# A new order of the instructions of all four engines behind the last unit of a fused two-layer kernel

### Which function is being tuned?

```python
x = x + _layernorm(_L0_attn_ref(_layernorm(x), ...))      # x: 8 sequences x 256 tokens x 512
x = x + _layernorm(_L0_ffn_ref(_layernorm(x), ...))
...
# _L0_attn_ref: 4 layers on h = x @ Win.T + bin (64 wide): convolution and feed-forward, then layernorm and @ Wout.T
# _L0_ffn_ref:
query = hidden_states @ Wq.T
rq = query @ Wr.T
rk = aux_keys @ Wr.T
router_scores = jnp.einsum('bsr,nr->bsn', rq, rk) / np.sqrt(RDIM) + log_rel
top_scores, top_idx = jax.lax.top_k(router_scores, K)     # 8 of 128 slots
sel_keys = aux_keys[top_idx]
attn = jnp.einsum('bsd,bskd->bsk', query, sel_keys) / np.sqrt(BOT) + log_rel[top_idx]
w = jax.nn.softmax(attn, axis=-1)
sel_vals = aux_values[top_idx]
aux_out = jnp.einsum('bsk,bskh->bsh', w, sel_vals)
aux_out = aux_out @ Wvd.T @ Wvu.T
u = _uncertainty(hidden_states, ...)    # log1p(var) over its mean on all tokens, and a small gelu network
u_norm = jnp.clip((u - TAU_LOW) / (TAU_HIGH - TAU_LOW), 0.0, 1.0)
gate = jax.nn.sigmoid(gate_w1 * u_norm + gate_bias)
gate = jnp.where(gate < EARLY_EXIT, 0.0, gate)
return hidden_states + gate[..., None] * aux_out
```

### Which lines change?

Each engine's list of calls behind the last unit is put in another order. On POOL `carried` and `mix_constants` move back. On ACT the first `gelu` calls come earlier, between the `scaled` pairs. On DVE `project`, `unscore` and `learned` are interleaved anew, `learned(4)` to `learned(7)` no longer stand between `select(1)` and `gate_sum`, and `sigmoid_gate` and `factors` stand behind one more `select` each. On PE `scores(0)` comes ahead of `turn1(UNITS + 3)`, `mean_sum` stands ahead of `turn_q(5)` and `scores(3)`, and `turn_e` and `turn_f` move. `project_x` gets a wait on `e2`, and `keep_busy` reads the constant `M` in place of `XT`. There are 7 `keep_busy` matmuls in either kernel.

```diff
@@ -496,29 +496,29 @@
                     pool.wait_ge(mf_set, 1)
                     pool.memset(MF[:, :, ZD:ZD + 2], float(VOCAB) ** -0.5).then_inc(mf_set, 1)
             cross(0)
+            rho(0)
             cross(1)
-            rho(0)
+            norm(UNITS + 2, ss1, rs1)
             first_rstd(0)
-            norm(UNITS + 2, ss1, rs1)
-            carried(0)
             rho(1)
             cross(2)
             first_rstd(1)
             rho(2)
+            carried(0)
             norm(UNITS + 3, ss1, rs1)
             first_rstd(2)
+            carried(1)
             cross(3)
             rho(3)
-            carried(1)
             carried(2)
             first_rstd(3)
             gate_variance()
             gate_log()
-            mix_constants()
             gate_ratio()
             gate_sum()
             gate_learned()
             gate_level()
+            mix_constants()
             gate()
             mix(0)
             mix(1)
@@ -744,78 +744,78 @@
             last_z(UNITS + 1)
             square(UNITS + 2, (a2, UNITS - 1), sq1)
             z_out(UNITS - 1)
+            scaled(0)
+            scaled(1)
+            last_z(UNITS + 2)
             silu2(UNITS - 1, 0)
             silu2(UNITS - 1, 1)
-            last_z(UNITS + 2)
-            scaled(0)
-            scaled(1)
+            gelu(0)
             x_out(12)
+            gelu(1)
+            square(UNITS + 3, (a2, UNITS), sq1)
             scaled(2)
             scaled(3)
-            square(UNITS + 3, (a2, UNITS), sq1)
-            gelu(0)
+            gelu(2)
             x_out(13)
+            qt_out(0)
+            x_out(14)
+            gelu(3)
             scaled(4)
             scaled(5)
-            gelu(1)
-            qt_out(0)
-            x_out(14)
+            gelu(4)
+            last_z(UNITS + 3)
+            x_out(15)
             scaled(6)
             scaled(7)
-            gelu(2)
-            gelu(3)
-            last_z(UNITS + 3)
-            x_out(15)
             scaled(8)
             scaled(9)
-            gelu(4)
             qt_out(1)
             qt_out(2)
             scaled(10)
             scaled(11)
-            qt_out(3)
             gelu(5)
             scaled(12)
             scaled(13)
-            qt_out(4)
+            qt_out(3)
             gelu(6)
-            qt_out(5)
             gelu(7)
             log_variance()
+            qt_out(4)
             exps(0)
-            exps(1)
+            qt_out(5)
             learned_exp()
             e_out(0)
-            exps(2)
+            exps(1)
+            scaled(14)
+            scaled(15)
             y_out(0)
             e_out(1)
+            qt_out(6)
+            exps(2)
+            y_out(1)
             gate_exp()
-            qt_out(6)
-            scaled(14)
-            scaled(15)
-            y_out(1)
+            exps(3)
             e_out(2)
-            exps(3)
+            exps(4)
...
@@ -1214,81 +1214,81 @@
                                          op0=ALU.mult, op1=ALU.add).then_inc(out_ready, 1)
 
             scale_last(UNITS + 1)
+            gram_products(0)
             scale(UNITS - 1, rs2, z2)
-            gram_products(0)
             gram_sums(0)
+            sum_squares(UNITS + 2, sq1, ss1)
+            project(0)
             gram_products(1)
+            scale_last(UNITS + 2)
             first_variance(0)
-            project(0)
             gram_sums(1)
-            sum_squares(UNITS + 2, sq1, ss1)
-            scale_last(UNITS + 2)
+            first_variance(1)
+            unscore(0)
             project(1)
-            first_variance(1)
+            unscore(1)
             project(2)
-            unscore(0)
             gram_products(2)
+            gram_sums(2)
             sum_squares(UNITS + 3, sq1, ss1)
-            gram_sums(2)
             learned(0)
+            learned(1)
+            unscore(2)
             project(3)
-            unscore(1)
+            learned(2)
+            first_variance(2)
             scale_last(UNITS + 3)
-            unscore(2)
-            first_variance(2)
             unscore(3)
             project(4)
             unscore(4)
-            learned(1)
-            learned(2)
             learned(3)
+            select(0)
+            learned(4)
             gram_products(3)
             gram_sums(3)
-            select(0)
             project(5)
+            unscore(5)
             project(6)
             first_variance(3)
-            unscore(5)
+            learned(5)
             project(7)
             unscore(6)
             unscore(7)
+            learned(6)
             log_inverse()
+            learned(7)
             select(1)
-            learned(4)
-            learned(5)
-            learned(6)
-            learned(7)
             gate_sum()
             select(2)
             gate_mean()
             sigmoid_level()
             select(3)
-            sigmoid_gate()
             dots(0)
             select(4)
+            sigmoid_gate()
             dots(1)
             select(5)
             dots(2)
+            select(6)
             factors(0)
             dots(3)
-            select(6)
+            select(7)
             dots(4)
             finish(0)
+            factors(1)
+            dots(5)
             finish(1)
-            factors(1)
             finish(2)
-            select(7)
-            dots(5)
+            dots(6)
             finish(3)
+            dots(7)
             finish(4)
-            dots(6)
+            factors(2)
             finish(5)
-            factors(2)
...
@@ -1341,6 +1341,8 @@
                     pe.wait_ge(xa_read, t)
                 if t > 4:
                     pe.wait_ge(late_read, LATE_OUTS[LATES - 1])
+                if t == 3 * GT:
+                    pe.wait_ge(e2, UNITS)
                 g, j = t // GT, t % GT
                 for c in range(VC):
                     last = pe.matmul(XBANK.get(t, LB)[:, 0:XW], XT[:, g, c, j * P:(j + 1) * P], M[:, c, PADS:MW], start=(c == 0),
@@ -1563,7 +1565,8 @@
             def keep_busy(n):
 
                 for i in range(n):
-                    pe.matmul(SPARE[:, :], ident[:, :], XT[:, 0, 0, :], start=True, stop=True)
+                    pe.matmul(SPARE[:, :], ident[:, :], M[:, :, :].rearrange("p c n -> p (c n)")[:, 0:VOCAB], start=True,
+                              stop=True)
 
             def mean_sum():
                 pe.wait_ge(gsum_in, 1)
@@ -1581,85 +1584,84 @@
             gram(0)
             turn1(UNITS + 1)
             project(UNITS - 2)
+            mixed(0)
             gram(1)
             turn2(UNITS - 1, 3 * GT)
-            mixed(0)
+            mixed(1)
+            turn1(UNITS + 2)
+            project_x(12)
             hidden(UNITS - 1)
-            mixed(1)
-            project_x(12)
             mixed(2)
-            turn1(UNITS + 2)
+            gram(2)
             project(UNITS - 1)
-            gram(2)
+            mixed(3)
             project_x(13)
+            mixed(4)
             turn_q(0)
-            mixed(3)
             project_x(14)
-            mixed(4)
+            scores(0)
             turn1(UNITS + 3)
             project_x(15)
             gram(3)
-            turn_q(1)
-            scores(0)
-            turn_q(2)
             mixed(5)
             mixed(6)
+            turn_q(1)
+            turn_q(2)
+            keep_busy(1)
+            mixed(7)
             turn_q(3)
-            keep_busy(1)
+            keep_busy(2)
             turn_q(4)
-            mixed(7)
-            turn_q(5)
-            keep_busy(1)
             scores(1)
             scores(2)
-            scores(3)
             keep_busy(3)
             mean_sum()
+            turn_q(5)
+            scores(3)
+            keep_busy(1)
             turn_e(0, 0)
             turn_q(6)
+            memory(0)
             scores(4)
-            keep_busy(1)
-            memory(0)
             turn_e(1, 0)
+            memory(1)
             scores(5)
-            memory(1)
-            keep_busy(1)
             turn_e(2, 0)
-            turn_q(7)
-            memory(2)
             scores(6)
             turn_e(3, 0)
+            memory(2)
+            turn_q(7)
             scores(7)
+            turn_e(4, 0)
             memory(3)
-            turn_e(4, 0)
-            turn_f(0, 5)
+            turn_e(5, 0)
+            turn_f(0, 6)
             memory(4)
-            turn_f(1, 5)
             output(0)
+            turn_f(1, 6)
             output(1)
-            turn_e(5, 2)
+            memory(5)
+            turn_e(6, 2)
             output(2)
-            memory(5)
-            turn_f(2, 6)
-            turn_e(6, 3)
+            turn_e(7, 2)
+            memory(6)
+            turn_f(2, 8)
             output(3)
+            memory(7)
             output(4)
-            turn_f(3, 7)
-            memory(6)
-            turn_e(7, 4)
+            turn_f(3, 8)
             output(5)
-            memory(7)
             output(6)
             turn_f(4, 8)
```

(59 more changed lines are left out.)

### What did one profiled run look like?

One profiled execution on the slowest core, in us unless ns is written; L12 is line 12 of the kernel. 1 busy time (PEld: TensorE's weight loads), 2 busy tenths in 40 slices (PEclk: granted clock), 3 DMA queues, 4 the chain that ended last, 5 costly groups with the idle time before them and its releaser, 6 DMA issues.

```text
span 208.3 us, 3676 instructions
## 1 busy us (share of the span) xinstructions
PE 182.2 (87%) x1210; PEld 147.4 (71%) x1210; DVE 152.3 (73%) x475; ACT 110.4 (53%) x280; POOL 83.8 (40%) x142
## 2 busy tenths in 40 slices
PE   0799879567999989899999999999996789897992
PEld 0799879447988778788989988989984345454430
DVE  6798979765687676775666686364999498798772
ACT  1661894944566557665646564535672935655110
POOL 4124552651444413444422444455535704454500
PEclk9999999999999999999999999999999699999998
DMA  5999980000000000000000000000000000004465
GB/s 166 374 403 407 420 322 1 5 0 0 2 5 0 0 3 0 0 3 0 0 0 3 0 0 3 0 0 5 2 0 0 0 3 2 0 14 166 179 233 218
DMA packets 5504, 15.30 MB, mean 73 GB/s; under 512 B 925, under 2 KB 1965, under 8 KB 4462
## 3 DMA queue, kind: packets, MB, share of 16 engines
q1 hardware_dynamic: 5486, 15.07, 19.1%
HBM read 10.87 MB, written 4.19 MB: 72 GB/s over the span
## 4 chain that ended last, share of the span: by engine, by line
PE 60%; DVE 19%; POOL 8%; ACT 5%; issue 5%; DMA 1%; SPq 0%; POOLq 0%; DVEq 0%; ACTq 0%
PE bank L1453 14%; PE bank L1346 8%; PE bank L1438 7%; PE bank L1410 5%; PE bank L1386 5%; POOL RS L354 4%; PE bank L1560 4%; PE bank L1398 3%; PE bank L1566 3%; DVE Z L980 2%; ACT XA L581 2%; PE bank L1495 2%; PE bank L1484 1%; DVE SS L974 1%; PE bank L1424 1%
## 5 line engine op out<-in xcount | busy, mean ns | idle before, releaser
L354 POOL TENSOR_TENSOR RS<-SS,nhalf 128x4 f32<-128x4 f32 x36 | 43.0, 1206 | 63.8 <-DVE SS L974 63.7
L974 DVE TENSOR_REDUCE SS<-SQ 128x4 f32<-128x260 f32 x36 | 15.1, 422 | 24.8 <-ACT SQ L623 24.0
L1453 PE MATMUL bank<-ffst,HD 128*128 128x128 f32 x256 | 31.2, 275 | 0.0
L1453 PEld LDWEIGHTS bank<-ffst,HD 128*128 128x128 f32 x256 | 29.9, 192 | 0.2
L1346 PE MATMUL bank<-M,XT 128*128 128x226 f32 x128 | 27.7, 361 | 0.0
L647 ACT ACTIVATE HD<-bank,b1r 128x512 f32<-128x512 f32 x32 | 20.2, 683 | 12.3 <-PE bank L1438 12.3
L1346 PEld LDWEIGHTS bank<-M,XT 128*128 128x128 f32 x128 | 23.3, 189 | 3.2 <-issue 3.0
L623 ACT ACTIVATE SQ<-bank 128x256 f32<-128x256 f32 x36 | 13.8, 383 | 16.7 <-PE bank L1453 10.7
L1013 DVE TENSOR_TENSOR_SCAN V<-cvst,U 128x514 f32<-128x514 f32 x16 | 19.5, 1219 | 0.0
L1386 PE MATMUL bank<-wcc,XT 128*128 128x128 f32 x128 | 17.2, 299 | 2.2 <-DMA XT<-in_xT 1.1
L628 ACT ACTIVATE Y<-bank,cvst 128x512 f32<-128x512 f32 x16 | 12.5, 780 | 12.0 <-PE bank L1398 12.0
(11 more groups left out here) (264 smaller groups left out, 337.3 us busy)
## 6 DMA issues: line engine op xcount, KB each, us to landing
XT<-in_xT SPq DMA_DIRECT2D x4, 1024.0 KB, 12.1
X<-in_x SPq DMA_DIRECT2D x4, 1024.0 KB, 14.0
out<-X SPq DMA_DIRECT2D x8, 512.0 KB, 2.8
w1r<-in_w1d SPq DMA_DIRECT2D x1, 516.0 KB, 11.9
lt<-in_late SPq DMA_DIRECT2D x1, 449.5 KB, 19.3
M<-in_mraw SPq DMA_DIRECT2D x1, 448.0 KB
w2r<-in_w2n SPq DMA_DIRECT2D x1, 256.0 KB, 7.0
winr<-in_win SPq DMA_DIRECT2D x1, 254.0 KB, 2.6
```

The source lines that it names most:

```text
L354: pool.tensor_tensor(RS[:, g, :], SS[:, g, :], nhalf[:, :], ALU.pow).then_inc(done, 1)
L974: dve.tensor_reduce(SS[:, g, :], SQ[:, g, :, :], AX.X, ALU.add).then_inc(done, 1)
L1453: last = pe.matmul(HK[g][:, j * P:(j + 1) * P], HD[:, u % 2, a, at:at + P], ffst[:, L, a * P:(a + 1) * P], start=False, stop=True, skip_gr ...
```

### What were the times without the change?

| | |
|---|---|
| time, median of 2 runs | 213.7 us (212.96 to 214.43) |
| the profiled execution: its own time, its span | 210.25 us, 208.3 us |
| PE busy over the span | 182.2 us (87%) |
| DVE busy | 152.3 us (73%) |
| ACT busy | 110.4 us (53%) |
| POOL busy | 83.8 us (40%) |
| chain that ended last, by engine | PE 60%, DVE 19%, POOL 8%, ACT 5%, issue 5% |

### What was expected?

DVE's work plus the waits in it was taken to bound the part behind the last unit. The gains summed to 1.3 + 0.9 = 2.2 us, for a forecast of 211.5 us, range 208.3 to 215.0.

### Faster or slower?

Faster: a run takes 2.1% less time than it did.

| | before | after |
|---|---|---|
| time, median | 212.16 us (10 runs) | 206.8 us (11 runs) |
| the profiled execution: its own time, its span | 210.25 us, 208.3 us | 204.94 us, 202.9 us |
| mean granted clock of PE in it | 0.988 | 1.00 |
| PE busy | 182.2 us (87%) | 180.7 us (89%) |
| DVE busy | 152.3 us (73%) | 152.2 us (75%) |

The ratio after to before is 0.9791, with a 95% interval of 0.9744 to 0.9838: the kernel became faster by 2.1%, or 4.4 us. That is beyond its interval, but on which side of 2% it lies is not settled. The ratio leaves out executions more than 1.5% above the fastest of the same kernel, so it is not the ratio of the two medians (5.4 us apart). DVE does the same 152 us of work; what went is its idle time.

A forecast was written before the change was run, and what follows sets the result against it.

The forecast's parts named there:

- What bounds the part: Behind the last unit: no engine is full, DVE comes nearest, so DVE's work plus the waits in it set the time.
- The first term: Second selection on DVE waits 2.2 us for scores, late on PE; calls spread ahead of it fill about 1.3 us.
- The gate's sum: Ready on DVE sooner, taken late by PE; turning the exponentials waits behind three more calls, so nothing was counted.
- the factors' wait: Batches' factors wait 1.4 us in all for GpSimd's mix; one more selection ahead of each first factor removes about 0.9 us.
- the outputs' wait: Wait of 3.0 us for outputs in the tail, where PE and DVE alternate; let stand, no gain counted.
- The way to the slower side: Last group's scaling on DVE behind more learned part: chain and gate start later, 2.2 us wait doubles, about 216 us.
- the lower clock: PE's granted clock falls to 0.73 from 160 to 165 us; no size was given.

### Why was the prediction wrong?

The forecast was that 1% comes off the time; it was 2.1%. The new order has three parts: its early half (up to DVE's second selection), its middle (from there to `dots(2)`: the calls around the gate's sum, and those between them on PE and ScalarE) and its tail (behind `dots(2)`). These are the lengths of two stretches in the runs, between the start of `gram(0)` on PE, of `dots(2)` on DVE and of the last `finish` on DVE, in us. The clock of PE fell inside them only in the first row:

| kernel | `gram(0)` to `dots(2)` | `dots(2)` to the last `finish` |
|---|---|---|
| before, clock fallen inside | 45.77 | 24.37 |
| old order with only the tail new | 44.28 | 22.94 |
| old order with one more matmul that nobody reads | 44.28 | 24.36 |
| only the early half new | 43.23 | 24.35 |
| new, tail put back | 41.84 | 24.41 |
| new | 41.85 | 22.93 |

**The main cause.** The order is worth 3.9 us, in three parts that add up: the early half 44.28 - 43.23 = 1.05 us, the middle 43.23 - 41.84 = 1.4 us, and the tail 24.37 - 22.93 = 1.4 us (the new kernel's two stretches against those of the old order at full clock: 68.6 - 64.8 = 3.9 us). Executions of the two kernels at the same mean clock say the same: spans of 208.3 to 208.6 us against 204.6 to 204.7 at 0.988, and of 210.3 to 210.6 against 206.5 at 0.979. The timed difference of 4.4 us (3.4 to 5.4, from the interval of the ratio) contains it. Nearly all of it is idle time of DVE, whose list is worked off in order: with the clock up, 8.6 us of idle time became 6.5 in the first stretch and 4.8 became 3.1 in the tail, 3.8 us together. The Trainium skill says so too, in "DVE: scalar operands, raw-bit mode, write accounting and state across instructions", section "Flops that outlive an instruction": the queue of DVE is one in-order queue. The run with PE's and ScalarE's old tail agrees: with the new order kept on DVE, it stood 5.7 us at three dots with finishes behind them.

**What bounds the part: right.** DVE's work plus its waits was said to set the time; its work stayed at 152 us, and the waits shrank.

**The first term, 1.3 us from the second selection's wait for its scores: near in size by luck.** The early half alone gained 1.05 us between the same marks, and the second selection came 1.06 us sooner behind `gram(0)` (29.37 against 30.43). But the wait of 2.2 us that the term was taken from held 1.5 us of a slower PE: with the old order and the clock at 1.00 it is 0.7 us. So no more than these 0.7 us can have come from it; the rest came from other waits of DVE. With the old order at full clock the waits were 1.9 us ahead of a group's products (L1066), 1.1 and 0.7 us for GpSimd's norms and 0.7 us for the scores; in the new kernel 0.8 us, none and 0.2 us, while 1.7 us for ScalarE's squares are new. Two of them, the 1.9 and the 0.7 us for a norm, lie ahead of 140 us, where the waits that the prediction went by begin. Here are the windows of just the stretch from `gram(0)` to `dots(2)`, first of the old order with only the tail new, then of the new kernel (from:to, length, then busy us of PE, weight loads, DVE, ScalarE and GpSimd, clock, DMA):

```profile
135.74:180.02 44.28, 39.79 (x242) 30.13 (x240) 35.71 (x159) 25.52 (x78) 22.16 (x49) 1.00 0.00 1
```

```profile
134.15:176.00 41.85, 40.05 (x240) 29.98 (x238) 35.35 (x160) 25.27 (x79) 22.38 (x49) 1.00 0.01 1
```

DVE is idle for 44.28 - 35.71 = 8.6 us in the one and 41.85 - 35.35 = 6.5 us in the other. And here is the tail, from `dots(2)` to the end of the last `finish`, first with the old tail put back into the new kernel, then of the new kernel:

```profile
179.20:204.36 25.16, 21.77 (x82) 10.51 (x82) 20.37 (x61) 8.23 (x31) 9.06 (x28) 1.00 0.38 143
```

```profile
176.00:199.68 23.68, 21.33 (x82) 10.73 (x82) 20.62 (x61) 8.10 (x31) 9.13 (x28) 1.00 0.41 152
```

DVE is idle for 25.16 - 20.37 = 4.8 us and for 23.68 - 20.62 = 3.1 us.

**The gate's sum, counted as nothing: this is the step that failed.** The prediction held that the sum is ready sooner but that turning the exponentials waits behind three more calls. It looked at PE's next call and not at DVE's list, in which the gate's mean stands ahead of the fourth selection. The learned part of four pairs used to stand between the second selection and the sum and covered PE's delay. Moved forward, it leaves DVE waiting there: with the early half alone, 1.22 us for PE's sum, which stands behind three matmuls that nobody reads, and 0.46 us for GpSimd, which works out constants first. The new middle, in which both stand out of the way, is 1.4 us shorter. PE's sum is one half of that: with `turn_q(5)` and `scores(3)` alone put back ahead of it in the new kernel the wait was 1.78 us, 1.0 us of it replaced another wait at `dots(0)`, and 0.76 us were lost. The other 0.6 us were not taken apart.

**The tail, 0.9 us from the factors' wait and nothing from the outputs' wait: under-sized.** The 1.4 us for GpSimd's mix went entirely, and the wait for the outputs, which was let stand, fell from 3.0 to 2.3 us. With the tail alone new, 24.37 us became 22.94: 1.4 us. That is less than the 2.1 us by which these waits shrank; DVE was busy for 0.25 us more (20.62 against 20.37) and had more small gaps. The longest of the waits for the outputs was 1.00 us before, at the sixth `finish`: PE came to its outputs only behind turning the last pair's exponentials, for which it had itself waited 0.68 us for ScalarE. The new tail turns them earlier, and the longest wait is 0.57 us, at the fourth `finish`. These are PE's wait and DVE's before, and DVE's after:

```profile
191.53 0.41 PE L1530 MATMUL bank<-ident,U 128*128 128x128 f32 x2 [0.68 <-ACT V L724]
...
192.84 0.75 DVE L1213 SCALAR_TENSOR_TENSOR X<-X,GX,bank 128x512 f32<-128x512 f32 x1 [1.00 <-PE bank L1560]
```

```profile
186.24 0.75 DVE L1213 SCALAR_TENSOR_TENSOR X<-X,GX,bank 128x512 f32<-128x512 f32 x1 [0.57 <-PE bank L1562]
```

At the very end the wait did stay, with 0.42 us ahead of each of the last two pairs of finishes in the new kernel. The last factors now start 7.5 us ahead of the last `finish` (191.45 of 198.93 us) and not 6.6 (197.73 of 204.37), and PE runs the last outputs without a gap. This is the timeline of PE in the new kernel:

```profile
191.68 1.10 PE L1562 MATMUL bank<-FM,V 128*128 128x512 f32 x2
192.61 0.38 PE L1553 MATMUL bank<-ident,F 128*128 128x128 f32 x2
192.88 1.95 PE L1562 MATMUL bank<-FM,V 128*128 128x512 f32 x4
194.67 0.38 PE L1553 MATMUL bank<-ident,F 128*128 128x128 f32 x2
194.91 3.98 PE L1562 MATMUL bank<-FM,V 128*128 128x512 f32 x8
```

and with the old tail put back into it, with a gap of 0.31 us that DVE's finish ends:

```profile
197.66 0.44 PE L1553 MATMUL bank<-ident,F 128*128 128x128 f32 x2
198.41 1.95 PE L1562 MATMUL bank<-FM,V 128*128 128x512 f32 x4 [0.31 <-DVE X L1213]
```

**The way to the slower side: did not come.** The last group's chain was to start later. `gram(3)` did start later, at 154.93 us against 153.65, yet the last `first_rstd` started at 159.76 against 160.57: from `rho(3)` on GpSimd to `first_variance(3)` on DVE it took 1.83 us (157.30 to 159.13) where it had taken 3.05 (156.90 to 159.95).

**Time.** 211.5 us was worked out from a median of 213.7 us of two runs; ten runs of the same kernel gave 212.16. That is 1.5 us of the miss, and 3.2 us (2.2 forecast, 5.4 between the medians) the rest. Of these the order is 3.9 - 2.2 = 1.7 us. The other 1.5 us are most likely the clock, which is not shown: its mean was 0.965 to 0.989 in 42 executions of the kernel before and 0.979 to 1.00 in 12 of the new one. The prediction named the lower clock and gave it no term.

What stays open: which single move inside the early half gave its 1.05 us, what gave the other 0.6 us of the middle, and whether the new order, in which PE is busy for all of the 5 us from 160 to 165, has itself a part in the higher clock.

### What carries over to other kernels?

When a call moves forward out of a gap, look at what the gap was covering: the work that filled the time until another engine's result must be replaced, or that result must come sooner too. Orders of several engines are one design: the tail gained 1.4 us with PE, ScalarE and DVE changed together and lost 4.0 us against the old one with DVE's alone. And before a wait is entered into a sum, look at the clock of the engine waited for; part of it may not belong to the order.

### What did the runs show of the hardware?

The granted clock of PE falls at different places in different executions of the same early instructions. In the profiled run of the kernel before it was 0.73 between 160 and 165 us, and in windows of 1 us it was 0.50 (1.2 GHz) from 163 to 165 us. From 158 to 163 us, where the fall begins, PE had been busy for 2.02 us of 5. With the old order in the same stretch and only the tail new the same idle time came 1.5 us later; PE was busy for 2.04 us of 5 from 160 to 165 us, and the clock stayed at 1.00 (2.4 GHz). That run had its fall in the first layer instead, and reached `gram(0)` at 135.74 us in place of 134.23; others, with two to four slices of the page lowered, at 137.4 to 137.8. The page "TensorE: Matmul & The Clock Gate" of the Trainium skill, section "What's actually happening", has the gate set by how busy PE has been recently; after one of two like stretches the clock fell and after the other it did not, so the busy share of the stretch did not foretell it. One fall inside the changed part cost 45.77 - 44.28 = 1.5 us. In the profiled run of the new kernel no fall showed at all, which makes the pair of traces look 1.5 us further apart than the orders are.
